# Feed-forward 1's second block and its border with attention in another order, and attention's loads in pieces begun at fixed key tiles

## The chip, the cores and the metric

The kernel runs on the 8 cores of one Trainium2 chip. Each core works on one sequence of 2048 tokens with 1024 features, in float32 in memory and bf16 on TensorE. The cores don't talk to each other. The metric is the time of one execution on the device in microseconds (us), that of the slowest core.

## The reference, cut to what matters

```python
x = x + 0.5 * ffn(layernorm(x), W_r, W_k, W_v, mu_r, mu_k)     # feed-forward 1
x = x + attn(layernorm(x), ...)                                # attention and MLP inside
x = x + 0.5 * ffn(layernorm(x), W_r, W_k, W_v, mu_r, mu_k)     # feed-forward 3

def ffn(x, ...):
    x_prev = x shifted by one token
    xr, xk = mu_r * x + (1 - mu_r) * x_prev, mu_k * x + (1 - mu_k) * x_prev
    return sigmoid(xr @ W_r.T) * (square(relu(xk @ W_k.T)) @ W_v.T)

def attn(hidden, ...):
    x = layernorm(hidden)
    Q, K, V = low-rank projections of x, 16 heads of 64 (ranks 48)
    ctx = softmax(causal(Q @ K.T / 8)) @ V
    h = hidden + ctx @ out_U @ out_V + out_b
    return h + gelu(layernorm(h) @ fc1_U @ fc1_V + fc1_b) @ fc2_U @ fc2_V + fc2_b
```

## The kernel before, in words

Each engine has its instructions in an order written out by hand; semaphores join the engines. Phase 0 is feed-forward 1, phase 1 attention, phase 2 the output projection and the MLP, phase 3 feed-forward 3. A function `pe_x`, `act_x`, `dve_x`, `pool_x` or `sp_x` holds what that engine does.

**Feed-forward 1** runs over four blocks (b = 0 to 3) of 512 tokens. On TensorE (PE) a block is K (L354, 64 matmuls into the four double PSUM banks `DB`), R (L368, 64) and V (L380, 64), each in four parts. The other steps of a block:
- ScalarE (ACT): `act_relu` (four, L389) and `act_sig` (four, L395); `act_z` (L580) writes normalized rows of X into the four buffers `zt`. SyncE (SP) then transposes them by DMA (L594), into `zTa` for the next block's mix (group A) or into `x1T`, the input of attention (group B). `act_sd_a` and `act_sd_b` are the square roots before that.
- VectorE (DVE): `dve_sq` (L400); `dve_mix_k` (L452 to L467, gives XK, the input of K) and `dve_mix_r` (L475 to L479, gives XR, the input of R); `dve_kv` (L408), which empties a part of V; `dve_stats_a` and `dve_stats_b` (L419, L422), the statistics for groups A and B; `dve_rs_a`, `dve_rs_b`, the reciprocals; `dve_aff1` (L545), gain and bias of `x1T`.
- GpSimd (POOL): `pool_add` (L413) adds the result of `dve_kv` to X. The first one waits until XK of block 1 is there. `dve_kv` of part t waits for the add of part t - 2, since it has two buffers.

Who waits for whom: V's parts 2 and 3 wait for `dve_kv` of parts 0 and 1 (the same banks), K's parts of the next block for the last sigmoids and the last `dve_kv`, and R's for the relus and sigmoids. `act_z` waits for its reciprocals and for the transposes of the group before. The order of the groups is A1, A2, B0, A3, B1, B2, B3.

**The border**: attention needs small products first: `G` (L810), `qb` (L815), `Wq` (L825), and then Q and K (L840) and V (L848) of head pair 0. These are called units; each goes through one of two PSUM banks `UB`, which lie in the last of feed-forward 1's double banks, and DVE empties them (`dve_unit`). `prelude` is the list of units that stand ahead of the first key tile.

**Attention** runs over 8 head pairs, in each over four query blocks j, and in each of these over key tiles, 4(j + 1) of them: 40 tiles and 20 steps of two tiles for each pair. For each tile there is QK (L969), the exponential on ACT (L979), on the diagonal a mask on DVE (L986), and AV (L1004). `a_qk` counts the QKs done, so it is a clock in key tiles: pair p begins at 40p. Between them stand the units of later pairs (`slots`), and in pair 7 the 16 units `W` (L888), which give the merged output weight `Wo`. At the end of each (pair, j) the sums of the softmax go round by small DMAs of SP: `l_d` (one step later), `lg` (two), reciprocal on DVE, `dve_rec`, L1046 (four), `r_d` (five), `rb` (six), and `dve_norm`, L1053 (nine). Both DVE steps stand in the same order as masks, units and `dve_ctx`, so DVE stands still when such a DMA is late.

**Loads in attention** are issued by POOL, in order: the weights `qUT` and `kU` of a pair; after tile 160 all of `outU`, `outV` and `fc1U` at once; after K of pair 7 the eight row tiles S0 to S7 from memory and `fc1V`; after the last unit S8 to S13, after tile 320 S14 and S15.

**Phase 2** begins with 16 `OP` jobs (L1272), each followed on DVE by `dve_op` (L1423), and the jobs `F` (L1287), which need the transposed `x2T`.

## Time and profile before

| | us |
|---|---|
| median of 3 runs | 1216.37 (1213.7 to 1217.86) |
| the profiled execution | 1216.82 |
| its span, first to last instruction, slowest core (5) | 1215.2 |
| spans of the 8 cores | 1200.6 to 1215.2 |
| PE busy | 1064.2 (88%) |
| DVE, ACT, POOL busy | 503.5, 534.1, 186.7 |
| PE waiting for named releasers, all lines | some 136 |
| mean granted TensorE clock of core 5 | 0.957 |

PE is the engine that has the most to do, so time is in its work, in its waits, and in the stretches in which its clock is granted at half rate. The other engines are looked at only where PE waits for them. The four phases meet in this execution at about 217, 673 and 1030 us.

### The profile page before, as it was taken

How to read it: one execution, taken by the hardware profiler on the slowest of the kernel's cores; microseconds unless marked ns; L12 is line 12 of the kernel's file. 1: busy time of each engine (PE TensorE's matmuls, PEld its weight loads, DVE VectorE, ACT ScalarE, POOL GpSimd, SP SyncE). 2: the span in 40 equal slices, each digit the busy share in tenths (PEclk: the TensorE clock that was granted, in tenths of full speed). 3: DMA queues.
4: the chain of work that ended last, by engine and by line, in shares of the span. 5: the costliest groups of instructions: out<-in, count | busy, mean ns of one | idle time of the engine just before them, and what ended most of it. 6: DMA issues, size and time to landing. Idle time of an engine off the chain costs nothing.

```text
span 1215.2 us, 15487 instructions; the slowest of 8 cores (1200.6 to 1215.2 us)
## 1 busy us (share of the span) xinstructions
PE 1064.2 (88%) x5500; PEld 447.6 (37%) x5500; DVE 503.5 (41%) x979; ACT 534.1 (44%) x646; POOL 186.7 (15%) x181
## 2 busy tenths in 40 slices
PE   2968999799989884788975877899999999999995
PEld 1423444343333321233321333344444444444442
DVE  6358764634443431444424565201202034545521
...
GB/s 164 206 153 139 90 81 168 122 28 58 15 28 15 33 52 119 28 15 15 46 193 90 138 113 70 113 208 104 36 53 18 1 10 51 80 101 55 52 70 70
DMA packets 103049, 97.18 MB, mean 80 GB/s; under 512 B 76288, under 2 KB 84608, under 8 KB 101440
## 3 DMA queue, kind: packets, MB, share of 16 engines
...
q14 instruction: 25, 0.20, 0.1%
...
## 4 chain that ended last, share of the span: by engine, by line
PE 71%; DMA 11%; DVE 8%; ACT 5%; issue 3%; SPq 1%; POOL 1%; POOLq 0%; ACTq 0%; DVEq 0%
PE ub L840 9%; PE db L1334 9%; PE db L1300 8%; PE db L354 8%; PE db L368 7%; PE db L380 7%; PE sd L969 5%; PE ct L1004 5%; DMA r_d<-rg 4%; PE ub L848 4%; ACT AT L979 3%; PE db L1287 2%; PE db L1272 2%; PE db L1313 2%; DMA l_d<-ctxu 2%
## 5 line engine op out<-in xcount | busy, mean ns | idle before, releaser
L979 ACT ACTIVATE AT<-sd 128x1024 bf16<-128x1024 f32 (+1 forms) x320 | 265.6, 898 | 169.9 <-PE sd L969 169.9
L1383 ACT ACTIVATE HM<-db,csts 128x512 bf16<-128x512 f32 x128 | 80.8, 684 | 139.0 <-PE db L1300 139.0
L969 PE MATMUL sd<-Qr,Kr 64*128 64x512 bf16 (+3 forms) x640 | 96.6, 356 | 30.0 <-ACT AT L979 29.6
L1334 PE MATMUL db<-HM,f2U 128*128 128x512 bf16 x512 | 120.3, 379 | 1.6 <-ACT HM L1383 1.6
L1300 PE MATMUL db<-P,f1V 128*128 128x512 bf16 x512 | 120.3, 379 | 0.1
L1004 PE MATMUL ct<-AT,VA 128*64 128x512 bf16 (+3 forms) x640 | 92.6, 368 | 31.7 <-DVE AT L986 31.5
L1334 PEld LDWEIGHTS db<-HM,f2U 128*128 128x128 bf16 x512 | 49.9, 98 | 62.5 <-issue 3.3
L1272 PE MATMUL db<-Wo,CN 128*128 128x512 bf16 x256 | 61.5, 403 | 13.1 <-ACT P L1371 9.7
L1300 PEld LDWEIGHTS db<-P,f1V 128*128 128x128 bf16 x512 | 50.0, 98 | 60.8 <-issue 0.8
L354 PE MATMUL db<-XKa,wk 128*128 128x512 bf16 x256 | 58.2, 389 | 10.7 <-DVE XKa L467 10.5
L380 PE MATMUL db<-wv,KAa 128*128 128x512 bf16 x256 | 57.7, 386 | 8.4 <-DVE tta L408 7.9
L840 PE MATMUL ub<-x1T,Wq 128*128 128x512 bf16 x256 | 63.8, 394 | 0.1
L1475 DVE CAST P<-db 128x1024 bf16<-128x1024 f32 x4 | 4.9, 1225 | 138.3 <-PE db L1334 138.3
L969 PEld LDWEIGHTS sd<-Qr,Kr 64*128 64x128 bf16 x640 | 25.7, 94 | 98.3 <-issue 95.0
L368 PE MATMUL db<-wr,XRa 128*128 128x512 bf16 x256 | 59.0, 392 | 3.2 <-ACT krla L389 3.2
L840 PE MATMUL ub<-x1T,kU 128*128 128x512 bf16 x256 | 61.3, 383 | 0.0
L413 POOL TENSOR_TENSOR X<-X,tta 128x1024 f32<-128x1024 f32 x16 | 37.4, 2350 | 154.7 <-DVE tta L408 86.4
L413 POOL TENSOR_TENSOR S<-S,ttb 128x1024 f32<-128x1024 f32 x16 | 37.5, 2345 | 141.4 <-DVE ttb L408 141.4
L1004 PEld LDWEIGHTS ct<-AT,VA 128*64 128x64 bf16 x640 | 26.4, 109 | 86.2 <-issue 82.6
L380 PE MATMUL db<-wv,KAb 128*128 128x512 bf16 x256 | 56.1, 379 | 0.1
L354 PE MATMUL db<-XKb,wk 128*128 128x512 bf16 x256 | 56.1, 379 | 0.0
L368 PE MATMUL db<-wr,XRb 128*128 128x512 bf16 x256 | 55.9, 379 | 0.0
...
## 6 DMA issues: line engine op xcount, KB each, us to landing
...
X<-x_in SPq DMA_DIRECT2D x2, 2048.0 KB, 13.8
...
f1V<-fc1V POOLq DMA_DIRECT2D x16, 256.0 KB, 26.3
...
```

Source lines behind the costliest of these rows:

```text
L354: m = pe.matmul(DB[p][:, TB * h:TB * (h + 1)], f.wk(c, dk), f.XK[:, TB * c:TB * (c + 1)], start=c == 0, stop=c == CH - 1)
L368: m = pe.matmul(DB[2 * t % 4][:, TB * h:TB * (h + 1)], XR[:, TB * c + 128 * t:TB * c + 128 * (t + 1)], f.wr(c)[:, TB * h:TB * (h + 1)], st ...
L380: m = pe.matmul(DB[2 * t % 4 + 1][:, TB * h:TB * (h + 1)], f.KA[:, TB * c + 128 * t:TB * c + 128 * (t + 1)], f.wv(c)[:, TB * h:TB * (h + 1 ...
L413: pool.tensor_tensor(xt, xt, f.tt[t % 2][:, :], ALU.add)._wait_ge(F.kv, 4 * b + t + 1).then_inc(F.add, 1)
L840: m = pe.matmul(bank[:, :], w[:, 128 * c:128 * (c + 1)], x1T[j][:, TB * c:TB * (c + 1)], start=c == 0, stop=c == CH - 1)
L969: m = pe.matmul(SD[q % 2][:, TB * s + off:TB * (s + 1)], Kr[p % 2][64 * s:64 * s + 64, 128 * i:128 * (i + 1)], Qr[p % 2][64 * s:64 * s + 6 ...
L979: act.activation(c3(AT[q % 4])[:, :, off:TB], c3(SD[q % 2])[:, :, off:TB], AF.Exp, scale=0.125)._wait_ge(a_qk, q + 1).then_inc(a_exp, 1)
L1004: m = pe.matmul(CT[k % 2][64 * s:64 * s + 64, off:TB], VA[p // 4][:, 512 * i + 64 * h:512 * i + 64 * (h + 1)], AT[q % 4][:, TB * s + off:T ...
L1272: m = pe.matmul(bank[:, TB * h:TB * (h + 1)], CN[b][:, TB * p + 128 * (t % 4):TB * p + 128 * (t % 4 + 1)], Wo[:, D * p + TB * h:D * p + TB ...
L1300: m = pe.matmul(bank[:, TB * e:TB * (e + 1)], f1V[ic // 8][:, 1024 * pc + 128 * (ic % 8):1024 * pc + 128 * (ic % 8 + 1)], P1[b][:, TB * pc ...
L1334: m = pe.matmul(DB[2 + p2 // 2][:, TB * (p2 % 2):TB * (p2 % 2 + 1)], f2U[ic // 8][:, 512 * (ic % 8) + 128 * p2:512 * (ic % 8) + 128 * (p2 ...
L1383: m = act.activation(HM[i % 4][:, TB * e:TB * (e + 1)], DB[job_db[("H", b, i)]][:, TB * e:TB * (e + 1)], AF.Gelu_apprx_tanh, bias=scol("fc ...
```

## The change

Part 1, feed-forward 1 and the border. In block 0 the statistics of block 2's rows leave DVE, and the mix of block 1 is put right behind the first `dve_kv`, with the second `dve_kv` inside it (new argument `kv`). In block 1 DVE now makes the statistics A2 between the squares, then all of B0, then the reciprocals A2 and B0; ACT writes the rows A2 and B0 together, after the second sigmoid. In block 3 PE gets the units G, qb and Wq (`early`) between the parts of R; DVE empties them and does `dve_aff1` of block 2 ahead of V; of block 3 it does so in attention's step 3. The load of `vU` waits until the transposes of B2 have landed. `prelude` is now Q, K, four V.

Part 2, the loads. `pool_at` holds POOL until a given key tile. Pieces of 128 x 1024 elements begin every second or third tile: `outU`, `outV`, `fc1U` in pair 4, half of `fc1V` in pair 5, S0 to S7, a quarter of `fc1V` and S8 to S13 in pair 7, the last quarter behind S15. So that these can come earlier, buffers have changed places (`Wo`, `f2V`, `HM`, two of `f1V`, buffers of feed-forward 3). The 16 units W stand in 12 steps, not 15.

```diff
-    Wo = at("Wo", NP * D, BF16, 176)
+    Wo = at("Wo", NP * D, BF16, 0)
...
-    def dve_mix_k(dve, F, f, b):
+    def dve_mix_k(dve, F, f, b, kv=None):
...
+        if kv:
+            dve_kv(dve, F, f, b - 1, kv)
         if b:
             dve.wait_ge(F.k, 4 * b)
...
                 pe_r(pe, F0, f0, b, t)
+                if b == NB - 1:
+
+                    for u in early[2 * t:2 * t + 2]:
+                        pe_unit(pe, u)
...
             act_sig(act, F0, f0, b, 0)
-            if b == 0:
-                act_sig(act, F0, f0, b, 1)
-                act_sd_a(act, 1)
-                act_z(act, "A", 1, range(4))
+            if b > 1:
+                act_z(act, "B", b - 1, [0, 1])
+            act_sig(act, F0, f0, b, 1)
+            if b > 1:
+                act_z(act, "B", b - 1, [2, 3])
             else:
-                act_z(act, "B", b - 1, [0, 1])
-                act_sig(act, F0, f0, b, 1)
-                act_z(act, "B", b - 1, [2, 3])
+                act_sd_a(act, b + 1)
+                act_z(act, "A", b + 1, range(4))
+            if b == 1:
+                act_sd_b(act, 0)
+                act_z(act, "B", 0, range(4))
...
-    prelude = [("G", 0), ("G", 1), ("V", 0, 0), ("qb",), ("Wq", 0, 0), ("Wq", 0, 1), ("V", 0, 1),
-               ("Q", 0, 0), ("K", 0, 0), ("V", 0, 2), ("V", 0, 3)]
+
+    early = [("G", 0), ("G", 1), ("qb",), ("Wq", 0, 0), ("Wq", 0, 1)]
+    prelude = [("Q", 0, 0), ("K", 0, 0)] + [("V", 0, t) for t in range(4)]
...
-    spread([("W", hc, h) for hc in range(NP) for h in range(2)], STEPS * 7, STEPS * 7 + 14)
+    spread([("W", hc, h) for hc in range(NP) for h in range(2)], STEPS * 7, STEPS * 7 + 11)
...
+            if g == 3:
+
+                dve_aff1(dve, NB - 1)
...
+    def pool_at(pool, p, i):
+
+        pool.wait_ge(a_qk, 40 * p + i)
...
+        pool.wait_ge(a_av, 160)
+        for i in range(6):
+            pool_at(pool, 4, 4 + 2 * i)
+            pool.dma_start(oU[:, 1024 * i:1024 * (i + 1)],
+                           dram["outU"][:, 1024 * i:1024 * (i + 1)]).then_inc(d_oU, 16)
+        for jc in range(6):
+            pool_at(pool, 4, 16 + 2 * jc)
+            pool.dma_start(oVp[jc][:, :], dram["outV"][:, D * jc:D * (jc + 1)]).then_inc(d_oV, 16)
+        for i in range(4):
+            pool_at(pool, 4, 28 + 2 * i)
...
+        pool_pair_weights(pool, 7)
+        for q in range(2):
+            for i in range(4):
+                pool_at(pool, 5, 8 + 3 * (4 * q + i))
+                pool_f1v(pool, q, i)
         for t in range(8):
+            pool_at(pool, 7, 2 + 2 * t)
             pool_reload(pool, t)
...
+        for i in range(4):
+            pool_at(pool, 7, 18 + 2 * i)
+            pool_f1v(pool, 2, i)
...
         for t in range(8, NT):
+            if t < 14:
+                pool_at(pool, 7, 26 + 2 * (t - 8))
             pool_reload(pool, t)
+
+        for i in range(4):
+            pool_f1v(pool, 3, i)
```

DVE at the end of block 0, before (its rows 48 to 57; `tta` are the results of `dve_kv`, `XRa`, `XKa` the mix, `BN_STATS` the statistics):

```order
48 L408 SCALAR_TENSOR_TENSOR tta_90<-db,rta_88 128x1024
49 L419 BN_STATS st_48<-X 128x6 x2
50 L422 BN_AGGR mvA<-st_48 128x2
...
53 L408 SCALAR_TENSOR_TENSOR tta_91<-db,rta_89 128x1024
54 L452 TENSOR_TENSOR XRa_83<-zTa_81 128x8x511
55 L454 TENSOR_TENSOR XRa_83<-zTa_81,halo_67 128x8
56 L457 COPY halo_66<-zTa_81 128x8
57 L461 TENSOR_SCALAR XKa<-XRa_83,csts 128x512 x8
```

The same place now:

```order
48 L408 SCALAR_TENSOR_TENSOR tta_90<-db,rta_88 128x1024
49 L452 TENSOR_TENSOR XRa_83<-zTa_81 128x8x511
50 L454 TENSOR_TENSOR XRa_83<-zTa_81,halo_67 128x8
51 L457 COPY halo_66<-zTa_81 128x8
52 L408 SCALAR_TENSOR_TENSOR tta_91<-db,rta_89 128x1024
53 L463 TENSOR_SCALAR XKa<-XRa_83,csts 128x512 x8
```

The statistics of block 2, which wait for a load, have left the path between the first and the second `tta`; the second now stands within the mix.

DVE in block 1, now, from the last square to the first `dve_kv` (`mvA`, `mvB` are the statistics of groups A and B, `rsA`, `rzB` their reciprocals):

```order
70 L400 TENSOR_TENSOR KAa<-krla_87 128x1024
71 L419 BN_STATS st_48<-X 128x6 x2
72 L422 BN_AGGR mvA<-st_48 128x2
...
80 L422 BN_AGGR mvB<-st_48 128x2
81 L528 TENSOR_SCALAR vvB<-mvB 128x4
...
83 L435 RECIPROCAL rsA<-sdA 128x4
...
85 L538 RECIPROCAL rzB<-sdB 128x2x4
...
87 L452 TENSOR_TENSOR XRa_82<-zTa_80 128x8x511
...
94 L479 TENSOR_TENSOR XRa_82<-XRa_82,zTa_80 128x8x511
...
96 L408 SCALAR_TENSOR_TENSOR tta_90<-db,rta_88 128x1024
```

Before, the reciprocal `rsA` stood behind the first square and ahead of all of `mvB`:

```order
69 L400 TENSOR_TENSOR KAa<-krla_86 128x1024
70 L435 RECIPROCAL rsA<-sdA 128x4
...
72 L419 BN_STATS st_48<-X 128x6 x2
73 L422 BN_AGGR mvB<-st_48 128x2
74 L400 TENSOR_TENSOR KAa<-krla_87 128x1024
...
77 L400 TENSOR_TENSOR KAa<-krla_86 128x1024
```

It has moved behind four squares and eight statistics; the mix and the first `tta` follow it as before.

POOL in pair 4 of attention, before and now (rows 45 to 54 before, 46 to 55 now):

```order
45 L1179 DMA oU<-outU 128x6144 [waits a_av]
46 L1181 DMA oV_134<-outV 128x1024
...
52 L1182 DMA f1U<-fc1U 128x4096
53 L1128 DMA qUT_113<-qUT 128x1024 [waits u_pe]
54 L1129 DMA kU_115<-kU 128x1024
```

```order
47 L1221 DMA oU<-outU 128x1024 [waits a_av,a_qk]
48 L1221 DMA oU<-outU 128x1024 [waits a_qk] x5
49 L1225 DMA oV_134<-outV 128x1024 [waits a_qk]
...
55 L1228 DMA f1U<-fc1U 128x1024 [waits a_qk] x4
56 L1158 DMA qUT_114<-qUT 128x1024 [waits u_pe]
```

Eight DMAs behind one wait have become sixteen, each with a wait of its own for a key tile; the weights of pair 6 now stand ahead of them, and only those of pair 7 behind.

## Rows read from the trace of the kernel before

**Rows 1.** Timeline of PE, blocks 0 to 2: start, length, instructions, idle before.

```profile
77.27 5.23 PE L380 MATMUL db<-wv,KAa 128*128 128x512 bf16 x16 [7.93 <-DVE tta L408]
84.47 3.61 PE L354 MATMUL db<-XKa,wk 128*128 128x512 bf16 x16 [1.97 <-DVE XKa L467]
...
105.52 13.49 PE L368 MATMUL db<-wr,XRa 128*128 128x512 bf16 x48 [3.22 <-ACT krla L389]
...
132.66 13.98 PE L354 MATMUL db<-XKa,wk 128*128 128x512 bf16 x64
```

**Rows 2.** Timeline of DVE, the same stretch.

```profile
62.47 1.22 DVE L408 SCALAR_TENSOR_TENSOR tta<-db,rta 128x1024 f32<-128x1024 f32 x1 [8.00 <-PE db L380]
...
77.04 2.28 DVE L452 TENSOR_TENSOR XRa<-zTa 128x4088 bf16<-128x4088 bf16 x1
...
90.33 5.08 DVE L475 TENSOR_SCALAR XRa<-XRa,csts 128x512 bf16<-128x512 bf16 x8
...
98.75 1.29 DVE L419 BATCH_NORM_STATS2 st<-X 128x6 f32<-128x512 f32 x2
...
110.31 2.29 DVE L452 TENSOR_TENSOR XRa<-zTa 128x4088 bf16<-128x4088 bf16 x1 [0.19 <-issue]
...
122.69 1.23 DVE L408 SCALAR_TENSOR_TENSOR tta<-db,rta 128x1024 f32<-128x1024 f32 x1
```

**Rows 3.** Timeline of POOL, the four adds of block 0.

```profile
84.36 9.32 POOL L413 TENSOR_TENSOR X<-X,tta 128x1024 f32<-128x1024 f32 x4 [68.35 <-DVE XKa L467]
```

**Rows 4.** Timeline of ACT, four rows of a group written.

```profile
54.57 4.64 ACT L580 ACTIVATE zt<-X,nmA,rsA 128x1024 bf16<-128x1024 f32 x4 [0.50 <-DVE nmA L436]
```

**Rows 5.** The tile zTa: its transposes, from issue to landing.

```profile
DMA to landing us min/median/max: 3.2/3.2/4.2
```

**Rows 6.** Timeline of PE, the border.

```profile
217.32 0.61 PE L810 MATMUL ub<-kVTb,qVT 128*128 128x128 bf16 x8 [1.62 <-DVE tta L408]
222.64 2.72 PE L848 MATMUL ub<-vU,x1T 128*128 128x384 bf16 x8 [4.71 <-DVE Gs L896]
...
242.47 0.34 PE L969 MATMUL sd<-Qr,Kr 64*128 64x256 bf16 x4
```

**Rows 7.** Timeline of DVE, the border.

```profile
218.48 3.32 DVE L545 TENSOR_SCALAR x1T<-x1T,csts 128x512 bf16<-128x512 bf16 x8
```

**Rows 8.** Stretches of pairs 4, 5 and 7: length, busy by engine, clock, DMA.

```profile
443.00:507.00 64.00, 40.31 (x226) 13.62 (x228) 15.09 (x37) 32.61 (x40) 5.29 (x10) 0.84 0.54 83
507.00:554.00 47.00, 40.49 (x274) 15.26 (x271) 22.44 (x49) 33.42 (x42) 1.07 (x2) 1.00 0.20 25
...
602.00:673.00 71.00, 49.11 (x262) 15.51 (x261) 28.34 (x57) 35.30 (x43) 16.55 (x32) 0.83 0.81 149
```

**Rows 9.** Waits of PE, 420 to 560 us: total, times, longest.

```profile
PE ct L1004 <- DVE AT L986: 18.4, 8, 13.2
```

**Rows 10.** Waits of PE, 560 to 780 us.

```profile
PE ct L1004 <- DVE AT L986: 12.2, 4, 6.2
...
PE ub L888 <- DVE Wo L937: 8.0, 2, 7.1
```

**Rows 11.** DMA issues, 394 to 445 us: size of one, us to landing.

```profile
kU<-kU POOLq DMA_DIRECT2D x1, 256.0 KB, 4.7
...
lg<-l_d SPq DMA_DIRECT2D x4, 4.0 KB, 1.5
```

**Rows 12.** DMA issues, 445 to 490 us.

```profile
oU<-outU POOLq DMA_DIRECT2D x1, 1536.0 KB, 13.2
...
lg<-l_d SPq DMA_DIRECT2D x3, 4.0 KB, 9.6
```

**Rows 13.** Timeline of DVE: a reciprocal under four loads, and the end of attention.

```profile
272.15 0.20 DVE L1046 RECIPROCAL rg<-lg 128x8 bf16<-128x8 f32 x1 [1.42 <-DMA lg<-l_d]
...
682.41 0.69 DVE L1053 TENSOR_TENSOR CN<-ctxu,rb 128x512 bf16<-128x512 f32 x1 [8.15 <-DMA rb<-r_d]
```

**Rows 14.** Timeline of PE: the first F job of phase 2.

```profile
713.88 9.52 PE L1287 MATMUL db<-x2T,f1U 128*128 128x512 bf16 x32 [7.47 <-DMA x2T<-zu]
```

More of the change, by code:

```diff
@@ L271, in build_program @@
     wv3 = at("wv3", CH * D, BF16, 16)
-    f3.zT = [at("zTb%d" % i, CH * TB, BF16, (0, 160)[i]) for i in range(2)]
-    f3.XR = [at("XRb%d" % i, CH * TB, BF16, (8, 56)[i]) for i in range(2)]
+    f3.zT = [at("zTb%d" % i, CH * TB, BF16, (176, 160)[i]) for i in range(2)]
+    f3.XR = [at("XRb%d" % i, CH * TB, BF16, (184, 56)[i]) for i in range(2)]
     f3.XK = at("XKb", CH * TB, BF16, 40)
@@ L277, in build_program @@
     f3.rt = [at("rtb%d" % i, 1024, BF16, 116 + 2 * i) for i in range(2)]
-    f3.tt = [at("ttb%d" % i, 1024, F32, 184 + 4 * i) for i in range(2)]
+    f3.tt = [at("ttb%d" % i, 1024, F32, 8 + 4 * i) for i in range(2)]
     f0.x = lambda t: X[:, D * t:D * (t + 1)]
@@ L635, in pe_phase0 @@
             for t in range(4):
+                if b == NB - 1 and t == 1:
+                    pe.wait_ge(u_ev, len(early))
                 pe_v(pe, F0, f0, b, t)
@@ L697, in dve_phase0 @@
                 dve_sq(dve, F0, f0, b, p)
-                if 1 <= b < NB - 1 and p == 0:
-                    dve_rs_a(dve, b + 1)
-                if b and p < 3:
+                if b == 1:
+                    dve_stats_a(dve, 2, p)
+                if b == 2:
+                    if p == 0:
+                        dve_rs_a(dve, 3)
+                if b > 1 and p < 3:
                     dve_stats_b(dve, b - 1, p)
-                if b and p == 2:
+                if b > 1 and p == 2:
                     dve_stats_b(dve, b - 1, 3)
+            if b == 1:
+                for k in range(4):
+                    dve_stats_b(dve, 0, k)
+                dve_rs_a(dve, 2)
             if b:
@@ L710, in dve_phase0 @@
                 dve_rs_a(dve, 1)
+                dve_kv(dve, F0, f0, 0, 0)
+                for k in range(4):
+                    dve.wait_ge(d_tr[k], 16 * (group("A", 1) + 1))
+                dve_mix_k(dve, F0, f0, 1, 1)
             elif b < NB - 1:
@@ L715, in dve_phase0 @@
                 dve_aff1(dve, b - 2)
-            for t in range(4):
-                dve_kv(dve, F0, f0, b, t)
-                if b == 0 and t == 1:
-                    dve_mix(dve, 1, dve_mix_k)
-                if b + 2 < NB and t < 2:
-                    dve_stats_a(dve, b + 2, 2 * t)
-                    dve_stats_a(dve, b + 2, 2 * t + 1)
+            if b == NB - 1:
+                for u in early:
+                    dve_unit(dve, u)
+                dve_aff1(dve, NB - 2)
+            for t in range(2 if b == 0 else 0, 4):
+                dve_kv(dve, F0, f0, b, t)
+                if b == 1 and t < 2:
+                    dve_stats_a(dve, 3, 2 * t)
+                    dve_stats_a(dve, 3, 2 * t + 1)
                 if b == NB - 1 and t:
@@ L726, in dve_phase0 @@
                 dve_mix(dve, 1, dve_mix_r)
-        dve_aff1(dve, NB - 2)
-        for u in prelude[:3]:
+        for u in prelude[:2]:
             dve_unit(dve, u)
         dve_stats_b(dve, NB - 1, 3)
-        for u in prelude[3:5]:
+        for u in prelude[2:4]:
             dve_unit(dve, u)
         dve_rs_b(dve, NB - 1)
-        for u in prelude[5:]:
+        for u in prelude[4:]:
             dve_unit(dve, u)
-        dve_aff1(dve, NB - 1)
     def dve_mix(dve, b, part):
@@ L779, in build_program @@
         spread(both, STEPS * p, STEPS * p + 19)
-    spread([("W", hc, h) for hc in range(NP) for h in range(2)], STEPS * 7, STEPS * 7 + 14)
+    spread([("W", hc, h) for hc in range(NP) for h in range(2)], STEPS * 7, STEPS * 7 + 11)
     order, unit_no = [], {}
-    for u in prelude + [u for s in slots for u in s]:
+    for u in early + prelude + [u for s in slots for u in s]:
         unit_no[u] = len(order)
@@ L802, in pe_unit @@
         elif g == 0:
+            pe.wait_ge(F0.relu, 16)
+        if g == len(early):
             pe.wait_ge(F0.kv, 16)
@@ L1163, in pool_phase0 @@
                     pool.wait_ge(F0.k, 16)
+                    for k in range(4):
+                        pool.wait_ge(d_tr[k], 16 * (group("B", 2) + 1))
                     pool.dma_start(vU[:, :], dram["vU"]).then_inc(d_vU, 16)
@@ L1168, in pool_phase0, with pool_f1v @@
                 pool_add(pool, F0, f0, b, t)
+    def pool_at(pool, p, i):
+        pool.wait_ge(a_qk, 40 * p + i)
+    def pool_f1v(pool, q, i):
+        pool.dma_start(f1V[q][:, 1024 * i:1024 * (i + 1)],
+                       dram["fc1V"][:, 4096 * q + 1024 * i:4096 * q + 1024 * (i + 1)]).then_inc(d_f1V[q], 16)
     def pool_phase1(pool):
-        for p in range(1, NP):
+        for p in range(1, 7):
             pool_pair_weights(pool, p)
```

38 lines of the change are left out of this document (13 added, 25 removed).

## The prediction

> **What bounds the kernel now.** I read the page first: PE is busy 88% of the span, so only PE's waits and its stretches at half clock can be won. The waits of PE by stretch say where: in feed-forward 1, in pairs 4 and 7 of attention, and at the start of phase 2. The timelines of PE and of the engine it waits for say why.
>
> In **block 0** DVE stands before the statistics of block 2, whose rows have not landed. The second `dve_kv` is behind them, so V's last part waits 7.93 us, K of block 1 another 1.97, and R 3.22 later on [rows 1]. At the **border** PE waits 1.62 and 4.71 us, the latter because `dve_aff1` (3.32 us) stands ahead of the first G on DVE [rows 6, 7].
>
> In **pairs 4 and 7** PE waits for masks and for `Wo`: 18.4 us, 13.2 of it at once, in the stretch of pair 4, then 12.2 and 8.0 [rows 9, 10]. These waits are DVE's, which stands before L1046 and L1053 until a small DMA has landed. `lg` takes 1.5 us to land in quiet stretches and 9.6 behind the big loads [rows 11, 12]. Pair 4 lasts 64 us and pair 7 71, at clocks 0.84 and 0.83; pair 5, with nearly the same work as pair 4, lasts 47 at clock 1.00 [rows 8]. At the end of attention `dve_norm` comes 8.15 us late [rows 13], `dve_op` stands behind it, and later PE waits 7.47 us for the transposed rows of `x2T` [rows 14].
>
> **Part 1, block 0.** The first `dve_kv` ends at 63.7 [rows 2]. The transposes A1 are there then: their rows are written at 59.2 [rows 4], and the last lands some 4.4 us later (3.2 [rows 5] and about 1.2 for its issue). The mix for K takes 7.3 us (from 77.04 to the first add of POOL at 84.36 [rows 2, 3]), with the second `dve_kv` in it 8.5: XK is there at 72.3. V's first part is done at 62.4, the three others take 3.45 each (a quarter of 13.8, the distance of such phases) and none has to wait: K begins at 72.8, R could begin at 86.6. The four adds run from 72.3 to 81.7 (2.33 each [rows 3]), `dve_kv` three and four come behind the first and second, the last ends at 78.3. The mix for R, again beside the adds, takes 5.08 plus 2.5 [rows 2]: 85.9, so R waits for nothing. V of block 1 begins at 100.4, before at 118.85 (13.8 ahead of K of block 2 at 132.66 [rows 1]): 18.4 us won up to here.
>
> **Part 1, block 1.** Here I expect it to be given back. From 85.9 DVE has four squares (0.6 each), eight statistics (1.29 and 0.16 each [rows 2]) and two small ones: to 100.4. Only then comes the reciprocal A2, so ACT writes the rows from 101.0 to 105.6 [rows 4] and the transposes land at 110.0. Both mixes take 12.4 us (110.31 to 122.69 [rows 2]), and only behind them is the first `dve_kv` of the block: 122.4 to 123.6. V's third part needs it. Its first two end at 107.3, so PE stands 16 us. After that it runs at half clock for a while: after 3.22 us of idleness 48 matmuls took 13.49 us instead of 10.4, after 7.93 us 16 took 5.23 instead of 3.5 [rows 1]; I take 2.4, between these excesses of 3.1 and 1.7. K of block 2 begins at 123.6 + 6.9 + 2.4 = 132.9, before at 132.66. That `dve_kv` begins within half a microsecond of its old place, 122.69. Sum of the first two blocks: **-0.2**. If the half-clock cost is nothing, it is +2.2; if a late add or transpose holds DVE, -3.
>
> **Part 1, border.** Five units move between the parts of R. They are some 1.8 us of PE (G, both together, 0.61 [rows 6]; the others a little more), hidden before in nothing and now too, so V ends 1.8 later, at 217.5 instead of 215.7. The last `dve_kv` ends at 218.9, Q and K follow at once and take 3.6, V four times 1.4. What is late next: the sums of B3 on DVE, behind which two V wait (1 us), then ACT, which must write four rows and load its tables before the first exponential: that is at 234.8, and the second QK pair can run at 236.0. Before it stood at 242.47 [rows 6]: 6.4 won. Against that `dve_aff1` (2.7 to 3.3 us [rows 7]) in step 3, of which I count 1. The load of `vU` now begins at 203; the like load of `oU`, also 1536 KB, landed after 13.2 us [rows 12]: 216.3, ahead of its user at 222.7. Sum: **+5.4** (2 to 7).
>
> **Part 2, pair 4.** From 64 us go the waits for the mask at its two long places, some 16.5 of the 18.4 [rows 9], and their half-clock time, twice about 2: 64 - 16.5 - 4 = 43.5, which agrees with pair 5 (47 us [rows 8]) without the eight small units it has more. What the pieces cost: 1536 KB landed in 13.2 us, so a piece of 256 KB is at most 2.2 us of DMA, begun every two tiles, that is every 2.35 (47 us for 40 tiles). A small DMA then finds at most one piece ahead of it, and the chain `l_d`, `lg` has about 3 us to spare in three steps of 2.35. Under four loads issued within 2 us the reciprocal at 272.15 held DVE 1.42 us [rows 13] and PE not at all. I count 3 for late sums: **+17.5** (8 to 20).
>
> **Part 2, pair 7.** From 71 us go 12.2 + 8.0 less about 1 of ordinary waits, 19, and three times 1.5 of half clock: 47.5. The units W now end in step 151, so the last eight steps have none and run at ACT's pace, 33.4 us for 40 tiles [rows 8] or 0.84 a tile, and the first twelve carry all: 1.5 more. In those last eight steps the pieces come every 1.7 us and S ones are twice as big in SBUF; here the small DMAs will be late, so 2.5 for that: 51.5. **+19.5** (9 to 23).
>
> **Part 2, phase 2.** `dve_norm` 8.15 us late [rows 13] and the 7.47 at F [rows 14] were the same queue. Now S8 to S13 are under way earlier, but S14, S15 and the last quarter of `fc1V` follow right behind attention. The first `dve_op` is bound by PE some 4 us behind the last AV, before some 10. **+5** (-2 to 9).
>
> A rule of the Trainium skill speaks against the second part: by DMA: Bandwidth & Descriptors (Queues, rings and completion order) each DMA engine goes round the queues packet by packet, so a small DMA would wait for a packet or a few, not for the backlog, and one piece in flight would delay it as much as all of them. By it the 9.6 us would stay wherever a piece is moving; it is the mechanism of the third and fourth rival, and no row here tells a single piece from a backlog.
>
> **Sum.** -0.2 + 5.4 + 17.5 + 19.5 + 5 = 47.2. The profiled span of 1215.2 becomes 1168; 1.6 lie around it (1216.82 less 1215.2), and the median was 0.45 under the profiled run: **1169**.
>
> **Rivals.**
> - *The wait in block 1 is small*: if ACT's rows A2 came early enough, up to 16 + 2.4 us more, 1151. Against it: DVE's order, which puts eight statistics and both mixes ahead of `dve_kv`. 7%.
> - *The queue's waits remain in half of the chains*, most in the last eight steps of pair 7: half of the 37 of pairs 4 and 7 lost, 1187. For it: the saturated end of pair 7. 22%. With the last quarter of `fc1V` colliding at phase 2 as well, 1192.
> - *One piece delays as much as all*: `lg` 8.1 us later, less 3 spare, holds DVE 5 us in each of seven chains (three in pair 4, four in pair 7), and half clock adds 2: 49 given back, 1218. 2%.
> - *Slower*: both `l_d` and `lg` are late by 8.1 under any piece, as in the wait of 13.2 [rows 9], in the same seven chains: 7 x (13.2 + 2) = 106 on top of 1169, 1275. It decides from 47 / 7 = 6.7 us for each chain. Against it: rows 13. 4%.
> - *The forecast*, with its parts within their ranges: 65%.
>
> **How the numbers follow.** The forecast's own cases lie between 1158 and 1180; the range reaches up into the second rival, and down by the good ends of pairs 4 and 7: 1156 to 1190, which leaves out the first, third and fourth and a part of the second. A difference of 0.3% is about what a measurement of this kernel can tell. Faster: 65 + 22 + 7 = 94%; same 2%; slower 4%.
>
> **What would show it.** Right: in the timeline of PE no wait between 58 and 107, then one of about 16 us before V's third part in block 1, for `dve_kv`; the first QK near 229; pair 4 of 44 to 49 us and pair 7 of 49 to 54, both at a clock over 0.95; `lg` landing in under 4 us. Wrong: a wait of several microseconds before L1046 in pair 4 (the pieces do hold the queue), K of block 2 well before 130 (then block 1 isn't bound as I say), or a long wait for `x2T` in phase 2.

## The result, and the profile after

| | us |
|---|---|
| median of before, 4 runs | 1217.11 (1213.7 to 1218.4) |
| median of the changed kernel, 4 runs | 1198.45 (1191.93 to 1200.78) |
| ratio | 0.9842, 95% interval 0.9812 to 0.9873 |
| the profiled execution of the changed kernel | 1200.63, span 1198.9 on its slowest core (3) |
| spans of its 8 cores | 1169.5 to 1198.9 |

The change makes the kernel 18.7 us faster, which is 1.6%. Under 2% it counts as the same, an outcome to which I had given a chance of 2%. I had said 48 us, in a range that ended at 1190. Feed-forward 1 and the border went nearly as I worked out. What failed is attention: loads in pieces still make the small DMAs late.

**Feed-forward 1.** The timeline of PE, core 3, and under it that of DVE (start, length, instructions, idle before), which answer [rows 1, 2]:

```profile
58.37 13.98 PE L380 MATMUL db<-wv,KAa 128*128 128x512 bf16 x64
72.18 14.08 PE L354 MATMUL db<-XKa,wk 128*128 128x512 bf16 x64
...
99.91 7.07 PE L380 MATMUL db<-wv,KAa 128*128 128x512 bf16 x32
122.16 8.84 PE L380 MATMUL db<-wv,KAa 128*128 128x512 bf16 x32 [15.18 <-DVE tta L408]
```

```profile
62.02 1.23 DVE L408 SCALAR_TENSOR_TENSOR tta<-db,rta 128x1024 f32<-128x1024 f32 x1 [7.32 <-PE db L380]
...
99.22 0.17 DVE L435 RECIPROCAL rsA<-sdA 128x4 f32<-128x4 f32 x1
...
104.46 0.20 DVE L538 RECIPROCAL rzB<-sdB 128x8 f32<-128x8 f32 x1 [4.86 <-ACT sdB L534]
...
108.41 2.29 DVE L452 TENSOR_TENSOR XRa<-zTa 128x4088 bf16<-128x4088 bf16 x1 [3.55 <-DMA zTa<-zt]
...
120.79 1.22 DVE L408 SCALAR_TENSOR_TENSOR tta<-db,rta 128x1024 f32<-128x1024 f32 x1
```

The waits of block 0 are gone. In block 1 the reciprocal A2 comes at 99.22, the mix at 108.41, and the first `dve_kv` at 120.79: PE stands 15.18 us. K of block 2 begins at 130.83, before at 132.66.

**The border**, timeline of PE, to be read against [rows 6]:

```profile
216.59 1.89 PE L867 MATMUL ub<-x1T,Wq 128*128 128x512 bf16 x8 [1.62 <-DVE tta L408]
...
223.31 2.76 PE L875 MATMUL ub<-vU,x1T 128*128 128x384 bf16 x16 [0.51 <-DVE VA L948]
...
232.95 0.28 PE L996 MATMUL sd<-Qr,Kr 64*128 64x256 bf16 x2 [1.53 <-ACT AT L1006]
```

The second QK pair is there at 232.95, before at 242.47.

**Attention.** Where pairs 5, 6 and 7 begin can be read in the timeline of PE: the first product of a pair's `Wq`, and in pair 7 the first unit W.

```profile
437.59 0.40 PE L852 MATMUL ub<-Gs,qUT 128*128 128x128 bf16 x4
...
492.54 0.40 PE L852 MATMUL ub<-Gs,qUT 128*128 128x128 bf16 x4
...
548.39 0.39 PE L852 MATMUL ub<-Gs,qUT 128*128 128x128 bf16 x4
...
595.33 1.04 PE L915 MATMUL ub<-oV,AoT 128*128 128x512 bf16 x4
```

They are the starts of pairs 4, 5, 6 and 7 of the changed kernel. With the same marks of before (core 5: 444.1, 509.0, 554.8, 603.4; attention ends at 673.5, now at 652.6) and the first F job (713.88 in [rows 14], now 698.26), the whole difference of the spans, 1215.2 less 1198.9 = 16.3 us, can be laid out. Each stage of before less that of after, slowest core against slowest core:

| stage | before | after, core 3 | won | predicted | after, core 4 |
|---|---|---|---|---|---|
| start of pair 4 | 444.1 | 437.6 | 6.5 | 5.2 | 435.8 |
| pair 4 | 64.9 | 54.9 | 9.9 | 17.5 | 54.6 |
| pair 5 | 45.8 | 55.9 | -10.0 | 0 | 47.1 |
| pair 6 | 48.6 | 46.9 | 1.7 | 0 | 48.5 |
| pair 7 | 70.1 | 57.3 | 12.8 | 19.5 | 52.5 |
| last AV to first F | 40.4 | 45.7 | -5.3 | 5 | 32.0 |
| the rest | | | 0.7 | 0 | |

Stretches of core 3, to be read against [rows 8]: pair 4, 47 us from the start of pair 5, the last 7 us of pair 6 with pair 7, and the start of phase 2; length, busy of PE, PEld, DVE, ACT and POOL, clock, DMA share, GB/s.

```profile
436.00:491.00 55.00, 40.02 (x236) 13.61 (x236) 16.24 (x39) 32.84 (x40) 9.55 (x19) 0.94 0.70 94
491.00:538.00 47.00, 35.25 (x216) 12.87 (x214) 18.64 (x42) 27.65 (x34) 5.25 (x10) 0.89 0.54 69
588.00:652.00 64.00, 52.43 (x296) 17.37 (x292) 31.90 (x64) 38.87 (x47) 12.68 (x24) 0.92 0.70 145
652.00:698.00 46.00, 31.24 (x132) 13.35 (x132) 31.43 (x54) 9.14 (x13) 8.48 (x16) 0.83 0.86 119
```

PE does the same 40 us of work in pair 4 as in [rows 8]; pair 5 now has a DMA share of 0.54 instead of 0.20 and does 35 us of work in the 47 in which it did 40. The clock follows the waits. DMA issues of pair 4 (436 to 491 us: size, us to landing), which answer [rows 11, 12]:

```profile
oU<-outU POOLq DMA_DIRECT2D x6, 256.0 KB, 5.0
oV<-outV POOLq DMA_DIRECT2D x6, 256.0 KB, 6.9
...
lg<-l_d SPq DMA_DIRECT2D x4, 4.0 KB, 4.5
```

A piece lands after 5.0 to 6.9 us (medians), and one begins every 2.7 us at the median, so two are in flight for half of the time and one or three for most of the rest. `lg` takes 4.5 us: better than the 9.6 of before, three times the 1.5 of a quiet stretch. What DVE makes of it, in the timeline of DVE:

```profile
448.97 0.20 DVE L1073 RECIPROCAL rg<-lg 128x8 bf16<-128x8 f32 x1 [6.47 <-DMA lg<-l_d]
...
469.43 0.20 DVE L1073 RECIPROCAL rg<-lg 128x8 bf16<-128x8 f32 x1 [8.49 <-DMA lg<-l_d]
...
662.41 0.69 DVE L1080 TENSOR_TENSOR CN<-ctxu,rb 128x512 bf16<-128x512 f32 x1 [9.07 <-DMA rb<-r_d]
...
677.38 0.69 DVE L1080 TENSOR_TENSOR CN<-ctxu,rb 128x512 bf16<-128x512 f32 x1 [4.11 <-DMA rb<-r_d]
```

Between `l_d` and `lg` 7.2 us pass on SP ahead of the 8.49. There the broadcast `rb` of the sum before stands between the two in SP's order, and SP waits 4.9 us for its `r_d`, itself a small DMA; then `lg` takes 6.1 us to land:

```profile
456.06 0.63 SPq L1045 DMA_DIRECT2D l_d<-ctxu  x2
461.69 1.44 SPq L1065 DMA_DIRECT2D rb<-r_d  x2
463.29 0.47 SPq L1052 DMA_DIRECT2D lg<-l_d  x1
```

And what PE does, first its waits for the mask from 436 to 640 us (total, times, longest), then its first F job:

```profile
PE ct L1031 <- DVE AT L1013: 20.3, 10, 5.0
```

```profile
698.26 2.29 PE L1335 MATMUL db<-x2T,f1U 128*128 128x512 bf16 x5 [13.53 <-DMA x2T<-zu]
```

The one wait of 13.2 has become many of 2.5 to 5 us, in pair 5 too, where there was none. It is so on every core: in the stretch of pair 4, 436 to 490 us, PE waits 6.0 to 12.3 us for masks on all eight, and pair 4 lasts 52.0 to 59.1. The last two waits of DVE above, 9.07 and 4.11, are followed at F by one of 13.53 (7.47 in [rows 14]).

**The cores.** Span and mean clock of two of the eight:

```profile
core 3: 1198.9 us, clock 0.967
core 4: 1169.5 us, clock 0.976
```

On core 4 the total of my prediction comes out, by luck: its pair 4 lasts 54.6 us like that of core 3, with 8.7 us of PE's waits for masks, and what is missing there is made up at the start, in phase 2 and in the rest. The other cores are 8 to 29 us above. It is not the core: in the next execution core 4 was the slowest, 1194.6, and core 2 the fastest, 1168.3. The spans of the four executions spread over 29.4, 26.3, 20.3 and 12.0 us; of the kernel before they did over 14.6 in the profiled one, and over 6.9 to 23.4, median 14.3, in those 21 beside the experiments in which no half of the chip ran at a lower clock than the other.

### The profile page after: what moved, and what is told of

Its sections match the earlier page's. It is cut to its first block, busy times and chain, and to the rows that moved or that the text cites. A ratio compares the mean times of both kernels' runs of the same rounds, so it can differ in the third digit from the quotient of the medians.

```text
span 1198.9 us, 15542 instructions; the slowest of 8 cores (1169.5 to 1198.9 us)
## 1 busy us (share of the span) xinstructions
PE 1059.2 (88%) x5500; PEld 447.2 (37%) x5500; DVE 503.6 (42%) x979; ACT 534.4 (45%) x646; POOL 190.6 (16%) x189
## 4 chain that ended last, share of the span: by engine, by line
PE 68%; DMA 12%; DVE 10%; ACT 4%; issue 3%; SPq 1%; POOL 1%; POOLq 0%; ACTq 0%; DVEq 0%
PE db L1382 9%; PE db L1348 8%; PE db L354 8%; PE ub L867 8%; PE db L380 7%; PE db L368 7%; PE sd L996 4%; PE ct L1031 4%; DMA r_d<-rg 4%; DMA lg<-l_d 4%; PE ub L875 3%; PE db L1335 2%; PE db L1361 2%; PE db L1320 2%; ACT AT L1006 2%
## 5 line engine op out<-in xcount | busy, mean ns | idle before, releaser
L1031 PE MATMUL ct<-AT,VA 128*64 128x512 bf16 (+3 forms) x640 | 93.3, 371 | 26.8 <-DVE AT L1013 26.7
L1320 PE MATMUL db<-Wo,CN 128*128 128x512 bf16 x256 | 62.4, 408 | 11.2 <-ACT P L1419 9.8
L380 PE MATMUL db<-wv,KAa 128*128 128x512 bf16 x256 | 57.8, 387 | 15.2 <-DVE tta L408 15.2
L368 PE MATMUL db<-wr,XRa 128*128 128x512 bf16 x256 | 56.4, 379 | 0.0
L368 PE MATMUL db<-wr,XRb 128*128 128x512 bf16 x256 | 55.9, 379 | 0.0
```

Source lines behind the costliest of these rows:

```text
L368: m = pe.matmul(DB[2 * t % 4][:, TB * h:TB * (h + 1)], XR[:, TB * c + 128 * t:TB * c + 128 * (t + 1)], f.wr(c)[:, TB * h:TB * (h + 1)], st ...
L380: m = pe.matmul(DB[2 * t % 4 + 1][:, TB * h:TB * (h + 1)], f.KA[:, TB * c + 128 * t:TB * c + 128 * (t + 1)], f.wv(c)[:, TB * h:TB * (h + 1 ...
L1031: m = pe.matmul(CT[k % 2][64 * s:64 * s + 64, off:TB], VA[p // 4][:, 512 * i + 64 * h:512 * i + 64 * (h + 1)], AT[q % 4][:, TB * s + off:T ...
L1320: m = pe.matmul(bank[:, TB * h:TB * (h + 1)], CN[b][:, TB * p + 128 * (t % 4):TB * p + 128 * (t % 4 + 1)], Wo[:, D * p + TB * h:D * p + TB ...
```

## The experiments

Theory: pieces in flight make every small DMA of SP late; DVE, in its strict order, stands before what they bring, and PE stands before DVE. Rivals: the waits come from DVE's order or the moved units; the two parts disturb each other; block 1's wait has another cause. All ratios are to the kernel before, run on the same chip beside them; us are this ratio of 1217. An interval reaches 4 to 9 us to either side, so a difference between two rows is known to some 6 to 12. Of the differences used below, those of the control to the changed kernel and of c8 to the control are within this, that of c10 to c11 stands at its edge, and the others are outside it, though some by little.

| | edit | ratio (95%) | us won |
|---|---|---|---|
| changed kernel | | 0.9842 (0.9812 to 0.9873) | 19 |
| e1_part1 | part 1 alone | 0.9945 (0.9907 to 0.9982) | 7 |
| e2_part2 | part 2 alone | 0.9897 (0.9847 to 0.9947) | 13 |
| e3_late | sums used later | 0.9753 (0.9715 to 0.9791) | 30 |
| e5_block1 | other order in block 1 | 0.9776 (0.9743 to 0.9810) | 27 |
| c0_copies | control with plain copies | 0.9816 (0.9772 to 0.9861) | 22 |
| c4_noload | no load in pairs 4, 5 | 0.9672 (0.9628 to 0.9716) | 40 |
| c8_half | pieces of pair 4 halved | 0.9756 (0.9696 to 0.9816) | 30 |
| c6_block1b | block 1, and A3 earlier | 0.9739 (0.9693 to 0.9784) | 32 |
| c7_q3after | last quarter of fc1V later | 0.9744 (0.9703 to 0.9785) | 31 |
| c9_thin | loads spread thin | 0.9730 (0.9671 to 0.9788) | 33 |
| c11_thinblk | c9 and c6 | 0.9624 (0.9554 to 0.9694) | 46 |
| c10_all | c11, sums used one step later | 0.9528 (0.9460 to 0.9595) | 57 |

**The parts alone**

> Part 1 alone (feed-forward and border), with the loads of attention as before. If the two parts do not touch each other, block 1 gives back what block 0 won, the first QK stands near 226 us instead of 236 to 237, and pairs 4 and 7 keep their old waits: 1217 less 10, so 1207 us (1204 to 1210). Rival, the parts help or hinder each other (the long waits of pairs 4 and 7 grow or shrink when attention begins elsewhere): outside 1204 to 1210.

> Part 2 alone (loads in pieces, moved buffers, 16 units W in 12 steps), feed-forward 1 and the border as before. The changed kernel is 18.7 us faster and part 1 explains some 10 of it, so part 2 by itself should give 8 to 9: 1208 us (1204 to 1212). My prediction had 42 for it, which would be 1175. In the trace several waits of DVE of 3 to 8 us before the reciprocal of the sums in pairs 4 and 7. Rival, part 2 is worth its 42 and only the combination loses it: under 1190.

Ratios 0.9945 and 0.9897: 7 us and 13. Their product is 0.9843, that of both together 0.9842, so within some 8 us the parts neither help nor hinder each other. Part 1 had 5.2 in my sum, which fits; part 2 had 42 and gives 13. In e1 core 3 keeps its wait of 12.5 us in pair 4, in e2 it has 3.67 and 6.44 there, 2.97 and 3.43 in pair 5, and 12.96 at F.

**The sums used later**

> The changed kernel with the same loads, but the two steps in which DVE uses what small DMAs bring stand later: the reciprocal 6 steps behind the last tile instead of 4, its return in step 6, the broadcast in 7, the normalization in 11 instead of 9. Theory (DVE's strict order turns late small DMAs into PE's waits): the waits of PE in pairs 4, 5 and 7, 23 us on the slowest core with some 4 of half clock, go nearly all; the phase 2 wait stays, because behind the last tile there are no steps to hide in: 1198 less 20 to 25, 1176 us (1172 to 1184). Rival (PE's waits in attention come from the pieces in another way, such as the units' buffers or memory contention on DVE's operands): no change, 1195 to 1200, and the waits are found before other instructions.

```diff
-    SUM, SPREAD, REC, BACK, BCAST, NORM = 1, 2, 4, 5, 6, 9
+    SUM, SPREAD, REC, BACK, BCAST, NORM = 1, 2, 6, 6, 7, 11
```

11 us better than the changed kernel instead of 20 to 25. PE's waits for the mask up to 640 us fell from 20.3 to 10.0 on core 3, and the wait at F went (2.0 us or less on every core), but a new one stands at the end of pair 7, of 11.6 to 20.6 us on all eight. PE, and under it SP:

```profile
652.65 0.96 PE L1031 MATMUL ct<-AT,VA 128*64 128x512 bf16 x4 [19.68 <-DVE AT L1013]
```

```profile
633.01 1.07 SPq L1065 DMA_DIRECT2D rb<-r_d  x2
634.18 1.88 SPq L1045 DMA_DIRECT2D l_d<-ctxu  x2
642.07 0.34 SPq L1052 DMA_DIRECT2D lg<-l_d  x1
```

SP has an order too. By moving the broadcast from step 6 to 7 behind the tile I had put it ahead of the next sum's `l_d` on SP; it waited for its `r_d` until 633, so that `l_d` went out only then, `lg` could follow only at 642, and the reciprocal came at 650.95. So late sums are the cause of at least half of the waits in the middle of attention (10 us are left there); at its end the same edit moves the wait rather than hides it.

**Block 1**

> The changed kernel with block 1 of feed-forward 1 in a better order on DVE: the reciprocal A2 ahead of the statistics B0, the first result of V ahead of the mix for K and the second inside it, as in block 0. Theory (the 15 us wait of block 1 is DVE's order alone, as predicted): PE no longer stands before V's third part, K of block 2 begins near 114 instead of 133, and all of it stays won to the end: 1198 less 15 and less some 2 of half clock, 1181 us (1177 to 1186). Rival (late transposes A2, or the mix for R of block 2 that now stands behind statistics of block 3, take its place): R of block 2 or K of block 2 waits, and less than half is won, over 1190.

```diff
+                dve_rs_a(dve, 2)
                 for k in range(4):
                     dve_stats_b(dve, 0, k)
-                dve_rs_a(dve, 2)
...
+            elif b == 1:
+                dve_kv(dve, F0, f0, 1, 0)
+                for k in range(4):
+                    dve.wait_ge(d_tr[k], 16 * (group("A", 2) + 1))
+                dve_mix_k(dve, F0, f0, 2, 1)
```

The 15 us wait is gone: it was DVE's order, as I had said. But 8 us stay of it, not 17. PE, and ACT under it:

```profile
117.34 15.59 PE L354 MATMUL db<-XKa,wk 128*128 128x512 bf16 x64 [3.25 <-DVE XKa L469]
...
137.46 3.61 PE L368 MATMUL db<-wr,XRa 128*128 128x512 bf16 x16 [1.08 <-ACT krla L389]
143.88 8.75 PE L368 MATMUL db<-wr,XRa 128*128 128x512 bf16 x32 [2.80 <-ACT rta L395]
```

```profile
130.87 2.37 ACT L582 ACTIVATE zt<-X,nmA,rsA 128x1024 bf16<-128x1024 f32 x2 [5.45 <-DVE nmA L436]
```

K of block 2 begins 13.5 us earlier (117.34, not 130.83), V of block 2 only 6.0 (152.47, not 158.46). R lies between them: ACT waited 5.45 us for the reciprocal A3 with relus behind it, and part of K and R ran at half clock (a mean of 0.89 from 117 to 133 us, 0.80 from 144 to 152.5). The mix also takes longer when POOL adds beside it: 4.37 us for L452 instead of 2.29.

**The control.** In all runs from here on SP's transposing DMAs are plain copies of the same tiles. These kernels leave out the transposition, so they don't compute the reference's result; their instructions, order and waits are otherwise as named.

> Control for the runs beside it. The changed kernel with each of its 60 transposing DMAs of SP replaced by a plain DMA copy of the same 128x1024 bf16 tile to the same place, so the rows are not transposed and the output is not the reference's; order, waits and places are the same. The transposes land after 3.2 us in quiet stretches; if a copy does too, nothing changes: 1198 us (1192 to 1201), the 15 us wait of block 1 and the late sums of pairs 4 and 7 as before. If copies are much quicker, the wait for x2T in phase 2 shrinks by some 3 us.

```diff
-            sp.dma_start_transpose(dst[:, :, 128 * k:128 * (k + 1)], zt[k][:, :]).then_inc(d_tr[k], 16)
+            sp.dma_start(dst[:, :, 128 * k:128 * (k + 1)], c3(zt[k], 128)).then_inc(d_tr[k], 16)
```

0.9816 against 0.9842, intervals that overlap; pair 4 of core 3 lasts 57.0 us, block 1 waits 14.42. It stands for the changed kernel, and the runs below are compared with it.

**The same step, mended twice**

> The control with block 1 in the better order of the run e5 (reciprocal A2 early, the first result of V ahead of the mix for K, the second in it) and one step more. In e5 the 15 us wait was gone, but R of block 2 lasted 19.7 us instead of 13.8, because ScalarE stood before the reciprocal A3, which DVE reached only behind the mix for R. Here the square root A3 stands ahead of the first relu of block 2 and the reciprocal A3 ahead of the mix for R. Theory: R of block 2 takes 13.8 to 15 us, V of block 2 begins near 146.5 instead of 152.5, the first QK comes at 214 to 215 us (226 in the changed kernel), and the time is the control less 10 (8 to 12), if nothing behind it gives that back: 1188 us. Rival (the mix for R itself is late): R still waits, first QK over 218. Second rival (what is won before attention is lost again at phase 2): first QK at 215 and still less than 5 us won.

```diff
+            if b == 2:
+                act_sd_a(act, 3)
             act_relu(act, F0, f0, b, 0)
-            if b == 2:
-                act_sd_a(act, 3)
```

(and `dve_rs_a(dve, 3)` ahead of the mix for R.) Timeline of PE, R of block 2, core 3:

```profile
133.13 7.07 PE L368 MATMUL db<-wr,XRa 128*128 128x512 bf16 x32
141.47 7.07 PE L368 MATMUL db<-wr,XRa 128*128 128x512 bf16 x32 [1.26 <-ACT rta L395]
```

R takes 15.2 us, the first QK comes at 216.55 (226.03 in the control), and the time is 9.4 us under the control: what is won before attention stays won. R and the QK are within 2 us of what the theory said; the time is within 1 of it, which is closer than such a difference can be known.

**No load in pairs 4 and 5**

> The control (plain copies instead of transposes) with no load in pairs 4 and 5: the 16 pieces of outU, outV and fc1U and the 8 pieces of fc1V are replaced by POOL writing zeros at the same tiles, so the output weights are wrong too; every semaphore and place is as in the control. Theory (the small DMAs are late because pieces are in flight): lg lands in 1.5 to 2 us, DVE stands nowhere over 1.5 us in pairs 4 and 5, PE loses none of its 15.5 us there on the slowest core, nor some 3 of half clock: the control less 15 to 19, about 1181 us (1177 to 1187). Rival (the waits there come from the order of DVE or from pair 4's own small work): they stay and the time is within 4 us of the control.

```diff
-            pool.dma_start(oU[:, 1024 * i:1024 * (i + 1)],
-                           dram["outU"][:, 1024 * i:1024 * (i + 1)]).then_inc(d_oU, 16)
+            pool.memset(oU[:, 1024 * i:1024 * (i + 1)], 0.0).then_inc(d_oU, 16)
```

and so for `outV`, `fc1U` and half of `fc1V`. Waits from 436 to 560 us, core 3; first the control, then this kernel:

```profile
DVE rg L1073 <- DMA lg<-l_d: 22.6, 6, 7.1
...
PE ct L1031 <- DVE AT L1013: 12.9, 8, 6.1
```

```profile
PE ct L1031 <- DVE AT L1013: 2.1, 7, 0.4
DVE rg L1073 <- DMA lg<-l_d: 1.9, 2, 1.6
```

17.5 us under the control, as expected (15 to 19). Pair 4 lasts 44.9 us, pair 5 45.9, on this core (57.0 and 50.2 in the control). That is about the length that my sum had for pair 4 (46.5 with 3 for late sums), but only without any load. The order of DVE, the wait points and the units are those of the control, so without late DMAs they cause no wait over 0.4 us.

**Half the bytes**

> The control (plain copies instead of transposes) with the 16 pieces of pair 4 half as wide (128x512, the other half is written with zeros by POOL, so the output weights are wrong too); the pieces of pairs 5 and 7 stay. It tells how a small DMA's delay goes with what is in flight. If it is the bytes ahead of it: lg in pair 4 (4.7 us median under pieces of 256 KB in the control, 1.7 to 2.3 without pieces) comes to about 3, and PE's waits in pair 4, 8 to 9 us on the slow cores of the control, go to under 4: the control less 5, 1187 us. If any piece in flight costs the same, lg stays over 4 in pair 4 and the waits shrink by less than half: 1190 to 1194.

```diff
-            pool.dma_start(oVp[jc][:, :], dram["outV"][:, D * jc:D * (jc + 1)]).then_inc(d_oV, 16)
+            pool.dma_start(oVp[jc][:, 0:512], dram["outV"][:, D * jc:D * jc + 512]).then_inc(d_oV, 16)
+            pool.memset(oVp[jc][:, 512:1024], 0.0).then_inc(half_ms, 1)
```

**The loads spread thin**

> The control with the same loads spread thin over more of attention: fc1V's first half in pairs 2 and 3 (a piece every 8 tiles), outU in pair 4 every 5 tiles, outV and fc1U in pair 5 every 4, S0 to S7 in pair 6 every 4 as soon as their places are free, fc1V's third quarter in pair 7 every 5 tiles, S8 to S11 every 4, S12 to S15 behind the first four OP jobs, fc1V's last quarter behind the second of fc2U. Nothing on DVE, PE or ScalarE is moved. Theory (what costs is how much is in flight when a small DMA goes out): pair 4 loses 3 us to waits instead of 8 to 9, pair 5 under 2 instead of 3, pair 7 under 3 instead of 7 to 10, phase 2 nothing instead of 4 to 9, and 3 us of half clock go with them: the control (1192) less 20 to 25, 1170 us (1165 to 1176). Rival (one piece in flight is as bad as two, so spreading only moves the waits into pairs 2, 3 and 6): less than 10 us won, over 1182, with new waits of DVE of 3 us and more in pairs 2, 3 and 6.

```diff
+        for q in range(2):
+            for i in range(4):
+                pool_at(pool, 2 + q, 8 + 8 * i)
+                pool_f1v(pool, q, i)
...
+            pool_at(pool, 4, 4 + 5 * i)
...
+            pool_at(pool, 5, 2 + 4 * i)
...
+        for i, t in enumerate((6, 7, 2, 3, 4, 5, 0, 1)):
+            pool_at(pool, 6, 10 + 4 * i)
```

`lg` in the DMA issues of 436 to 492 us on core 3, in the control, with half pieces, spread thin, and without loads:

```profile
lg<-l_d SPq DMA_DIRECT2D x4, 4.0 KB, 4.7
```

```profile
lg<-l_d SPq DMA_DIRECT2D x6, 4.0 KB, 2.9
```

```profile
lg<-l_d SPq DMA_DIRECT2D x6, 4.0 KB, 2.7
```

```profile
lg<-l_d SPq DMA_DIRECT2D x5, 4.0 KB, 2.2
```

Together with the 9.6 of [rows 12] these are five densities, and the denser the loads, the later a DMA of 4 KB lands; halving the pieces takes away 1.8 of the 2.5 us that they cost. In c8 PE's waits in pair 4 fell from 8.4 us (2.26 and 6.13) to one of 2.8, and the pair to 49.1 us; its time is 7 us under the control (two executions, intervals overlap). A medium density is a mixture, though: some of its `lg` meet a piece and some none. Sorted by the number of POOL's loads under way when `lg` goes out, over pairs 4 and 5 (436 to 545 us) of all eight cores, the control has medians of 1.7 us with none (12 DMAs), 3.6 with one (19), 4.7 with two (27) and 5.9 with three (8); c9 has 1.6 (25), 3.0 (40) and 4.0 (15). So the price grows with what is in flight, but the first piece alone costs 1.4 to 1.9 us, more than each further one. Spreading the loads thin makes such meetings rarer more than it makes one cheap. What c8 halved is not only the bytes in flight but also each packet, as the trace counts them, from 2,048 to 1,024 bytes; these runs don't tell the two apart.

c9 is 10.5 us under the control, not 20 to 25. It also moves the last quarter of `fc1V` back, as the run after this does by itself, so the 10.5 are not those of thin loads alone. Pair 4 lasts 45.3 us (57.0) and pair 7 48.2 (55.9), better than I expected; pair 5, with a piece every 4 tiles, still has one wait of 5.05, and phase 2 got worse on some cores. Core 2, the wait of DVE before its last normalization, and the copies to `x2T` in the 50 us before the first F job (min, median, max to landing):

```profile
647.43 0.69 DVE L1080 TENSOR_TENSOR CN<-ctxu,rb 128x512 bf16<-128x512 f32 x1 [6.77 <-DMA rb<-r_d]
```

```profile
DMA to landing us min/median/max: 4.1/11.2/14.5
```

F waits 17.96 us there. I had put S12 to S15 behind the first OP jobs, which is where the last sums go round, and `fc2U` follows at once. The load was moved out of one chain of small DMAs into the next.

**The last quarter of fc1V**

> The control with one move: the last quarter of fc1V (four pieces of 256 KB) is issued behind the second quarter of fc2U, when eight OP jobs are done, and no longer right behind S15 at attention's end. Theory (phase 2 begins late on the slow cores because the broadcasts of the last sums wait behind 2 MB issued at once, and DVE, which needs 4.2 us for each of the first eight rows of tiles, cannot make it up): DVE's waits before the last three normalizations, 9.07 and 4.11 us on the slowest core, halve, the first F job waits under 6 us instead of 13.5, and the time is the control less 4 to 8, 1192 us. Rival (it is the loads of pair 7 and S14, S15 that hold the queue): within 3 us of the control.

```diff
-        for i in range(4):
-            pool_f1v(pool, 3, i)
         for q in range(4):
             pool_f2u(pool, q)
+            if q == 1:
+                for i in range(4):
+                    pool_f1v(pool, 3, i)
```

8.8 us under the control. The first F job, in the control and here (core 3, timeline of PE):

```profile
684.08 1.44 PE L1335 MATMUL db<-x2T,f1U 128*128 128x512 bf16 x3 [6.17 <-DMA x2T<-zu]
```

```profile
675.78 1.46 PE L1335 MATMUL db<-x2T,f1U 128*128 128x512 bf16 x6
```

No wait is left before F on five of the cores and under 1 us on the others, where the control has 0.5 to 12.2. The same 1 MB, issued behind S15, was the loss of phase 2.

**All together**

> The thin loads of c9 together with the better order of block 1 of c6. If the two are independent, the gains add: c9 less 9 to 10 us. If block 1's gain is lost at a later place, less than 5.

> c11 with the reciprocal of the sums one step later (5 instead of 4 behind the last tile) and the normalization in step 10 instead of 9. If what waits are left in attention are late sums, it takes them: c11 less 2 to 5 us. If the end of pair 7 is the place where they count, as in the run e3 where the last sums then held PE 12 to 20 us at the end, it is slower than c11 by up to 5.

```diff
-    SUM, SPREAD, REC, BACK, BCAST, NORM = 1, 2, 4, 5, 6, 9
+    SUM, SPREAD, REC, BACK, BCAST, NORM = 1, 2, 5, 5, 6, 10
```

c11 is 13 us under c9 (9 to 10 expected), c10 another 12 under c11 (2 to 5 expected). Here SP's order is kept. In c10 PE's waits for the mask from 220 to 640 us are, on the slowest core (7),

```profile
PE ct L1036 <- DVE AT L1018: 4.2, 12, 0.6
```

none over 0.6 (up to 1.0 on the other cores), where the control had 17.5 with 6.1 as the longest on core 3; pair 4 lasts 44.9 us. The spans of this execution lie within 10.7 us (1140.6 to 1151.3), those of the other three within 26.8, 19.6 and 9.3, so the spread is not gone. With thin loads DVE still waits up to 3.7 us for a sum on core 7, but one step later this no longer reaches PE. Attention is not all of the difference to c11: there PE's waits for masks are over 1 us on two cores only (2.9 and 4.3), but F waits up to 11.6 us, in c10 up to 2.8. This version was timed with the plain copies only; of kernels that do the whole computation e3 is the fastest here, 0.9753. How c10 does with the transposes, which land later under load (7.2 us median in phase 2 of the changed kernel), stays open.

## Why the prediction was wrong, point by point

- **Block 0 and block 1 (-0.2): right**, step by step, and 2 us low. PE stands 15.18 us (16 predicted), K of block 2 at 130.83 (132.9), `dve_kv` at 120.79 (122.4), and e5 shows that DVE's order is the cause of the wait.
- **Border (+5.4): a little low.** The second QK pair is at 232.95, I had 236.0: ACT began its exponentials at 231.8, not 234.8. Pairs 0 to 3 gave some 3 us back, of which I had counted 1 for `dve_aff1`. At the start of pair 4 the account is 6.5 against 5.2, and e1 gives 7.
- **Pair 4 (+17.5): 9.9, the step that failed.** "A small DMA then finds at most one piece ahead of it": I took the time of a piece as a sixth of the 13.2 us of the whole, 2.2. But a sixth of a load's time is its share of the bandwidth, not its time to land; pieces took 5.0 to 6.9 us, and one to three were in flight. Even the one piece that I allowed costs `lg` about 2 us. "The chain has about 3 us to spare": more than one link of it was late. `lg` took 4.1 to 6.1 us instead of 1.5; ahead of it SP waited up to 3.1 us for `l_d` (1.0 at most in the quiet pair 5 of before) or, in the longest case, 4.9 for the `r_d` of the sum before. So DVE stood 2.6 to 8.5 us. The four waits are the first sign of being wrong that I had named. By taking the pieces away c4 gives 12.0 us back in pair 4 and 4.3 in pair 5 (7.6 and 10.0 are missing in my sum); c8 shows that it goes with the size of the pieces.
- **Pair 5 (0): -10.0 on the slowest core** (it lasts 47.1 to 56.0 us on the eight, 45.8 before). I had no term for it. The change puts eight pieces there, at every third tile, and I costed at nothing a load in a stretch that had been quiet. Beside phase 2 it is the largest miss.
- **Pair 7 (+19.5): 12.8**, the same step; 17.7 on core 4, where the sums happened to be in time.
- **Phase 2 (+5): -5.3.** "The first `dve_op` is bound by PE": it was bound by `dve_norm`, 9.07 us late behind 2 MB issued at once. I had named that queue and still given the term a gain. c7 takes the loss away.
- **The slowest of eight.** My sum follows one core through its mean waits, and the metric takes the worst of eight, another one from execution to execution. That the best core had 1169.5, where I had predicted a span of 1168, is luck and no support for the mechanism, since its pair 4 fell short like the others'. Where waits depend on how DMAs fall, the spread belongs in the sum: its median was 14 us before and is 23 now. It is no more than a part of the miss: pair 4 lasts 52.0 to 59.1 us on every core, and my sum had 46.5.
- **The third and fourth rival.** That one piece delays as much as all is not what the runs show: 3.0 to 3.6 us with one load under way, 5.9 with three, 9.6 behind the big loads. But one piece costs about 2 us at each link, and I had given it next to nothing. The Trainium skill, DMA: Bandwidth & Descriptors (Queues, rings and completion order), has each DMA engine go round the queues packet by packet. From that I had worked out these rivals; the growth from one load to three, all with packets of 2,048 bytes in the trace, speaks against what I made of it, and no run here shows the engines' order itself. The packets of `outU` before had 12,288 bytes, so the 9.6 us are not a pure measure of the backlog.
- **The second rival.** Waits in half of the chains with the collision at phase 2, 1192, was the nearest. I gave it 22% because of one row, the 1.42 us at 272.15 [rows 13]. Read again, with SP and POOL beside it, that row speaks for the rival: `l_d` had gone out at 263.94, before the loads began at 265.69, and only `lg` met them; it took 6.2 us to land. One link of the chain paid, and the slack covered all but 1.42 of it. In pair 4 both links pay.
